# A mixture of experts on one core: one multiply per expert moved from VectorE to GpSimd, and the last step put in the form of the others

## The chip, the core and the metric

One core of one Trainium2 chip. A core has five engines with a queue of instructions each: TensorE (matmuls), VectorE and ScalarE (elementwise), GpSimd (elementwise, and here all gathers and scatters by index), SyncE (plain transfers). They meet at semaphores. The metric is the device time of one launch in microseconds. Before: 1417.36 us, the median of three runs (1417.08, 1417.36 and 1423.9).

## The reference

Cross attention with a residual, then a mixture of experts with a residual, over 32 x 256 = 8192 tokens of width 256. The change touches the experts alone:

```python
logits = xf @ router_w.T                       # E = 8 experts, K = 2 per token
topw, topi = jax.lax.top_k(softmax(logits), K)
order = jnp.lexsort((-fw, fe))                 # by expert, then by falling weight
keep = rank < capacity                         # capacity = 1280 tokens for each expert
disp = zeros(E, capacity + 1, D).at[se, pos].set(xf[st])[:, :capacity]
eo = einsum(silu(disp @ wg) * (disp @ wu), wd) # F = 1024
out = zeros_like(xf).at[st].add(eo[...] * weight)
```

So for each expert a list of 1280 token numbers has to be made, the rows gathered, a gated product of 256 x 1024 computed, and the weighted result added to the output rows.

## The kernel before, in words

The first half of the program is the attention, which the change leaves alone. The second half, `experts`, runs 8 experts with 5 steps each (`CHUNKS`), a step being 256 tokens in two halves of 128 (`CH` = 2); steps are numbered `nn` = 0 to 39, and `q` = 0 to 4 inside an expert. All products are made of three half-precision terms (high x high, low x high, high x low), so every operand exists as a high and a low tile.

**One step on TensorE** (`pair`, L1368): the up-products in four parts, each 24 matmuls into `ps_g` and `ps_u` (L1343); after two of them four transposes of the next step's tokens (`ps_z`, L1327) and the 48 matmuls of the down-product of the step before (`ps_y`, L1357), then the other two parts. ScalarE makes `sg` of `ps_g`, VectorE `hs` = `ps_u` x `sg`, ScalarE its high half `hh`, VectorE the low half `hl` (L1690). ScalarE turns `ps_y` into the weighted result `y` (L1443), GpSimd adds it to the output (L1235).

**The list of the next expert** is made meanwhile, in pieces between these (`select` on VectorE, `help_select` on TensorE). Ten rounds of counting find the weight of the last kept token, ranks give each token a slot, and the slot is split in a high part (20 values) and a low part (64 values). `hits` (L1576) is one where a token's high part is j; `rhs` (L1581) is `hits` times the token's number; `hot` (L1591) is one where the low part is p, in four groups of 16 token tiles with two buffers. TensorE multiplies `hot` and `rhs`, 16 small matmuls for each group (L1297), and the sums are the list; `gidx` and `sidx` (L1612, L1613) are the indices for gather and scatter.

For expert e + 1 VectorE makes `hits` and `rhs` in step q = 2 of expert e, at its first turn; TensorE runs the first group of slot matmuls in the same step, between the third and the fourth part of the up-products, and three more groups in step q = 3. For expert 0 the whole list is made ahead of the first step, and nothing stands beside it on TensorE.

**GpSimd's order** is written out (L1243): in step nn it gathers the tokens of step nn + 2 (two indirect DMAs, L1219), then scatters the result of step nn - 1 (two indirect DMAs, L1235). Each scatter waits for the one before to have landed, since both add to the same rows:

```python
if due(nn * 2 + c):
    pool.wait_ge(added, 32 * nn + 16 * c)
```

`y` of step nn - 1 comes from ScalarE late in step nn, so these scatters in fact run while TensorE is already in step nn + 1, and the gathers behind them later still.

**The end** has its own forms. `down_last` (L1399) multiplies the first six of eight hidden blocks for both halves before it waits for the last `hl`, and uses a bank for each half; `weigh_last` (L1488) makes each half of `y` as soon as its bank is ready; `scatter_last` (L1255) waits once for all earlier scatters and then issues both of its own.

**Weights**: SyncE loads those of a later expert in three pieces of 1 MB, each when ScalarE and VectorE have split the piece before (`wh` L1433, `wl` L1684); VectorE splits in steps 1, 3 and 3 (`LOW_AT`).

Of the kernel before, what the change touches and what calls it, by code (L numbers as in the profile page):

```python
# [19 lines left out]
P = 128  # L20
# [4 lines left out]
ALU = mybir.AluOpType  # L25
ACT = mybir.ActivationFunctionType
AX_X = mybir.AxisListType.X

B, S, D = 32, 256, 256
H, HD = 16, 16  # L30
N = B * S
E, F = 8, 1024
K = 2
CAP = int(1.25 * N / E)
T = N // P
# [3 lines left out]
FC = F // P  # L39
# [32 lines left out]
def due(n):  # L72

    return not isinstance(n, int) or n > 0
# [912 lines left out]
CH = 2  # L987
CHUNKS = SLOTS // CH
CS = CH * P
PAIRS = FC // 2  # L990
# [26 lines left out]
def experts(nc, dram, wsel, wts, ident, raw):  # L1017

    out_rows, rows = dram["out_rows"], dram["rows_flat"]
    with ExitStack() as es:  # L1020
# [127 lines left out]
        def later(e):  # L1148

            return not isinstance(e, int) or e + 1 < E  # L1150
# [34 lines left out]
        def _(pool):  # L1185
# [37 lines left out]
            def scatter(nn, par, ep, q):  # L1223
# [6 lines left out]
                for c in range(CH):  # L1230
                    t = q * CH + c
                    if due(nn * 2 + c):
# [3 lines left out]
                        out=out_rows, out_offset=bass.IndirectOffsetOnAxis(ap=sidx[ep][:, t:t + 1], axis=0),  # L1236
                        in_=y[par][:, c, :], in_offset=None, compute_op=ALU.add).then_inc(added, 16)

            pool.wait_ge(wts_in, 16)
            gather(0, 0, 0, 0, 0)  # L1240
            gather(1, 1, 0, 0, 1)

            def pair(j):  # L1243
                for k in range(2 * CHUNKS):
                    ep, q = k // CHUNKS, k % CHUNKS
                    nn, e = j * (2 * CHUNKS) + k, j * 2 + ep
                    if q < CHUNKS - 2:
                        gather(nn + 2, k % 2, e, ep, q + 2)
                    elif later(e):
                        gather(nn + 2, k % 2, e + 1, 1 - ep, q + 2 - CHUNKS)  # L1250
                    if due(nn):
                        q1 = (q - 1) % CHUNKS
                        scatter(nn - 1, (k - 1) % 2, ep if q else 1 - ep, q1)

            def scatter_last(nn, par, ep, q):  # L1255

                pool.wait_ge(added, 32 * nn)
                for c in range(CH):
                    t = q * CH + c
                    pool.wait_ge(y_done, nn + 1 + c)  # L1260
                    nc.gpsimd.indirect_dma_start(  # L1261
                        out=out_rows, out_offset=bass.IndirectOffsetOnAxis(ap=sidx[ep][:, t:t + 1], axis=0),
                        in_=y[par][:, c, :], in_offset=None, compute_op=ALU.add).then_inc(added, 16)

            all_pairs(pool, pair)
            scatter_last(E * CHUNKS - 1, 1, 1, CHUNKS - 1)
            pool.wait_ge(added, 32 * E * CHUNKS)

        @block.tensor
        def _(pe):  # L1270
# [125 lines left out]
                    help_now(2)  # L1396
                    up(nn, par, ep, 3)

            def down_last(nn, par, ep):  # L1399

                banks = (ps_y[par], ps_y[1 - par])
                early, late = range(0, FC - 2), range(FC - 2, FC)
                pe.wait_ge(y_done, nn - 1)
                for part in (early, late):
                    pe.wait_ge(hl_done, PAIRS * nn + (PAIRS if part is late else PAIRS - 1))
                    for c in range(CH):
                        if c and part is early:
                            pe.wait_ge(y_done, nn)
                        terms = [(hx, w, f) for f in part
                                 for hx, w in ((hh[par], wh[ep]), (hl[par], wh[ep]), (hh[par], wl[ep]))]  # L1410
                        for k, (hx, w, f) in enumerate(terms):
                            a = 2 * GW + f * D
                            last = nc.tensor.matmul(banks[c][:, 0:D], hx[:, f, c * P:(c + 1) * P], w[:, a:a + D],  # L1413
                                                    start=(part is early and k == 0),
                                                    stop=(part is late and k == len(terms) - 1))
                        if part is late:
                            last.then_inc(y_mm, 1)

            all_pairs(pe, pair)
            down_last(E * CHUNKS - 1, 1, 1)  # L1420

        @block.scalar
        def _(act):
# [61 lines left out]
                        if m == 2 and q < PREP and later(e):  # L1485
                            split_high(e + 1, 1 - ep, q)

            def weigh_last(nn, par):  # L1488

                act.wait_ge(wsc_done, nn + 1)  # L1490
                act.wait_ge(added, 32 * (nn - 1))
                for c in range(CH):
                    act.wait_ge(y_mm, nn + 1 + c)
                    nc.scalar.activation(y[par][:, c, :], ps_y[par if c == 0 else 1 - par][:, 0:D], ACT.Copy,
                                         scale=wsc[nn % 3][:, c, :]).then_inc(y_done, 1)

            all_pairs(act, pair)
            weigh_last(E * CHUNKS - 1, 1)

        @block.vector  # L1500
        def _(dve):
# [71 lines left out]
            def slot_hits(e):  # L1573

                dve.wait_ge(place, 7 * e + 6)
                nc.vector.tensor_tensor(hits[:], je_x[:].unsqueeze(2).to_broadcast([P, T, HI]),  # L1576
                                        slot_j[:].unsqueeze(1).to_broadcast([P, T, HI]), ALU.is_equal).then_inc(hits_done, 1)
                dve.wait_ge(hits_done, e + 1)
                if due(e):
                    dve.wait_ge(hot_used, OHG * e)  # L1580
                nc.vector.tensor_tensor(rhs[:], hits[:], tok_v[:].unsqueeze(2).to_broadcast([P, T, HI]),  # L1581
                                        ALU.mult).then_inc(rhs_done, 1)

            def hot_group(e, g):

                if g == 0:
# [202 lines left out]
```

## Time and profile before

| | us |
|---|---|
| median of three runs | 1417.36 |
| the profiled execution | 1423.9 |
| its span, first to last instruction | 1422.2 |
| TensorE busy | 1284.8 (90%) |
| VectorE busy | 991.6 (70%) |
| ScalarE busy | 735.0 (52%) |
| GpSimd busy | 506.8 (36%) |
| mean granted clock of TensorE | 0.952 |

Shares are means over the span. In the 40 slices of the profile, attention takes the first 18 or 19, a thin stretch follows while expert 0's list is made, and from slice 21 on TensorE stands at nine tenths or more to the end. What matters for the change is read from the stretch from 683 us on: the head up to 731, the steps up to 1395, and the tail.

### The profile page before, as it was taken

What the parts mean: (1) busy time and instruction counts of PE and PEld (TensorE: products, weight loads), DVE (VectorE), ACT (ScalarE), POOL (GpSimd) and SP (SyncE); (2) the same over time, 40 slices, a digit from 0 to 9 for tenths busy, and PEclk for the clock granted to TensorE, in tenths of its full rate; (3) what the DMA queues carried; (4) which work ended last, traced back from release to release, by engine and by line L of the source; (5) the groups of instructions that cost most, each with busy time, mean ns of one, the idle gap of its engine ahead of it and who ended that gap; (6) DMA issues with size and microseconds to landing.
All of it is one profiled execution on the core that took longest, in us unless ns stands there. A gap on an engine that the chain in (4) does not pass through costs nothing.

```text
span 1422.2 us, 34169 instructions
## 1 busy us (share of the span) xinstructions
PE 1284.8 (90%) x12560; PEld 969.4 (68%) x12560; DVE 991.6 (70%) x1818; ACT 735.0 (52%) x1242; POOL 506.8 (36%) x575
## 2 busy tenths in 40 slices
PE   3799999999999999985159999999999999999995
PEld 2455555666666666543048888888888888888885
DVE  1787777777777777735868677877777787776332
ACT  2477777777777777752114343443434344343332
POOL 5234444434444444312012334343333434334322
PEclk9899999999999999966559999999999999999998
DMA  3244455544455545434311323323232233311212
GB/s 109 78 106 132 126 140 141 141 136 141 140 141 141 141 134 140 112 107 126 72 53 49 94 32 90 64 61 91 60 90 43 57 94 63 93 31 31 43 24 23
DMA packets 156364, 131.25 MB, mean 92 GB/s; under 512 B 32736, under 2 KB 143200, under 8 KB 156256
## 3 DMA queue, kind: packets, MB, share of 16 engines
q1 hardware_dynamic: 139744, 107.67, 26.7%
q0 software_dynamic: 15360, 21.31, 9.1%
q8 instruction: 73, 1.20, 0.4%
q10 hardware_dynamic: 1152, 0.79, 0.2%
q14 instruction: 35, 0.29, 0.1%
HBM read 71.38 MB, written 28.70 MB: 70 GB/s over the span
## 4 chain that ended last, share of the span: by engine, by line
PE 47%; DVE 3%; DMA 1%; POOL 1%; issue 0%; ACT 0%; DVEq 0%; POOLq 0%; ACTq 0%
PE ps_g L1343 15%; PE ps_u L1343 14%; PE ps_y L1357 14%; PE ps_i L1297 1%; PE ps_z L1327 1%; DVE mask L1518 1%; DVE cnt L1523 1%; DVE wl L1643 1%; DMA got<-rows,gidx 0%; PE ps_y L1413 0%; DMA out_rows<-y,sidx 0%; DVE hot L1591 0%; POOL out_rows L1261 0%; DVE best L1532 0%; DVE cand L1535 0%
## 5 line engine op out<-in xcount | busy, mean ns | idle before, releaser
L918 DVE TENSOR_REDUCE mx<-ps_s 128x4 f32<-128x1024 f32 x256 | 312.3, 1220 | 115.0 <-PE ps_s L554 114.9
L1475 ACT ACTIVATE sg<-ps_g 128x512 f32<-128x512 f32 x160 | 95.4, 596 | 412.3 <-PE ps_u L1343 410.6
L748 ACT ACTIVATE pT<-ps_k 128x1024 f32<-128x1024 f32 x256 | 260.2, 1016 | 83.1 <-PE ps_k L569 82.7
L1235 POOL DMA_INDIRECT out_rows<-y,sidx x78 | 151.5, 1943 | 361.8 <-ACT y L1443 194.2
L1710 DVE SCALAR_TENSOR_TENSOR hs<-ps_u,sg 128x512 f32<-128x512 f32 x160 | 110.3, 689 | 136.7 <-ACT sg L1475 135.9
L1343 PE MATMUL ps_g<-zh,wh 128*128 128x256 f16 x640 | 175.8, 275 | 1.3 <-DVE zl L1666 1.3
L1343 PE MATMUL ps_g<-zh,wl 128*128 128x256 f16 x640 | 175.8, 275 | 0.0
L1343 PE MATMUL ps_g<-zl,wh 128*128 128x256 f16 x640 | 175.7, 275 | 0.0
L1343 PE MATMUL ps_u<-zh,wh 128*128 128x256 f16 x640 | 175.2, 274 | 0.0
L1343 PE MATMUL ps_u<-zl,wh 128*128 128x256 f16 x640 | 175.1, 274 | 0.0
L1343 PE MATMUL ps_u<-zh,wl 128*128 128x256 f16 x640 | 175.1, 274 | 0.0
L1357 PE MATMUL ps_y<-wh,hh 128*128 128x256 f16 x624 | 170.1, 273 | 0.0
L1357 PE MATMUL ps_y<-wl,hh 128*128 128x256 f16 x624 | 170.1, 273 | 0.0
L1357 PE MATMUL ps_y<-wh,hl 128*128 128x256 f16 x624 | 170.1, 273 | 0.0
L583 PE MATMUL ps_v<-pT,va 128*32 128x256 f32 x2048 | 141.3, 395 | 1.1 <-ACT pT L748 1.1
L1219 POOL DMA_INDIRECT got<-rows,gidx x80 | 92.9, 1161 | 119.9 <-DVE sidx L1613 75.9
L554 PE MATMUL ps_s<-ka,qa 48*128 48x256 f16 x1024 | 100.3, 274 | 16.0 <-DVE mx L918 8.0
L1690 DVE TENSOR_TENSOR hl<-hs,hh 128x512 f16<-128x512 f32 x160 | 109.3, 683 | 7.6 <-ACT hh L1464 7.0
L569 PE MATMUL ps_k<-qa,ka 49*128 49x256 f16 x1024 | 102.4, 279 | 12.1 <-ACT pT L748 9.5
L503 POOL TENSOR_TENSOR ve<-mv,eps_sb 128x2 f32<-128x2 f32 x32 | 6.2, 195 | 283.1 <-DVE mv L975 283.1
L1464 ACT CAST hh<-hs 128x512 f16<-128x512 f32 x160 | 98.3, 614 | 0.4 <-DVE hs L1710 0.4
L569 PEld LDWEIGHTS ps_k<-qa,ka 49*128 49x128 f16 x1024 | 29.5, 95 | 90.3 <-issue 45.2
(185 smaller groups left out, 2641.1 us busy)
## 6 DMA issues: line engine op xcount, KB each, us to landing
xt<-in_x SPq DMA_DIRECT2D x32, 256.0 KB, 4.1
cT<-in_ctx SPq DMA_DIRECT2D x32, 256.0 KB, 2.9
qa<-qh SPq DMA_DIRECT2D x128, 64.0 KB
ka<-kh SPq DMA_DIRECT2D x128, 64.0 KB, 2.6
xr<-in_x SPq DMA_DIRECT2D x32, 256.0 KB, 2.8
rb<-rinv SPq DMA_DIRECT2D x32, 256.0 KB
out_rows<-x SPq DMA_DIRECT2D x32, 256.0 KB, 2.3
rows<-zr SPq DMA_DIRECT2D x32, 256.0 KB, 2.5
```

The source lines that it names most:

```text
L554: last = nc.tensor.matmul(ps_s[:, a * 512 + c * S:a * 512 + (c + 1) * S], qa[rB][lo:lo + KROWS, t, c * P:(c + 1) * P], ka[rB][lo:lo + KROW ...
L569: last = nc.tensor.matmul(ps_k[:, a * 512 + c * S:a * 512 + (c + 1) * S], ka[rC][lo:lo + KROWS + 1, t, c * P:(c + 1) * P], qa[rC][lo:lo + ...
L583: last = nc.tensor.matmul(ps_v[g // 2][32 * j:32 * j + 32, (g % 2) * S:(g % 2 + 1) * S], va[:, rr, g % 2, c, value_slot(s), :], pT[:, (s / ...
L748: nc.scalar.activation(pT[:, t % NPT, :, :, :].rearrange("p a c q -> p (a c q)"), ps_k[:], ACT.Exp, scale=SM_SCALE / M_SCALE).then_inc(p_d ...
L918: nc.vector.tensor_reduce(mx[:, t // 4, :, :, t % 4].rearrange("p c a -> p a c"), ps_s[:].rearrange("p (a c k) -> p a c k", a=KC, c=TC), A ...
L1235: nc.gpsimd.indirect_dma_start(out=out_rows, out_offset=bass.IndirectOffsetOnAxis(ap=sidx[ep][:, t:t + 1], axis=0), in_=y[par][:, c, :], i ...
L1343: last = nc.tensor.matmul(bank[:, h * CS:(h + 1) * CS], w[:, a:a + P], zz[:, c, :], start=(k == 0), stop=(k == len(terms) - 1))
L1357: last = nc.tensor.matmul(ps_y[par][:, c * D:(c + 1) * D], hx[:, f, c * P:(c + 1) * P], w[:, a:a + D], start=(k == 0), stop=(k == len(term ...
L1464: nc.scalar.copy(hh[par][:, 2 * m:2 * m + 2, :], hs[m % 2][:]).then_inc(hh_done, 1)
L1475: nc.scalar.activation(sg[m % 2][:], ps_g[m % 2][:].rearrange("p (c q) -> p c q", c=2), ACT.Silu, scale=1.0 / (Z_SCALE * W_SCALE)).then_in ...
L1690: nc.vector.tensor_tensor(hl[par][:, 2 * m:2 * m + 2, :], hs[m % 2][:], hh[par][:, 2 * m:2 * m + 2, :], ALU.subtract).then_inc(hl_done, 1)
L1710: nc.vector.scalar_tensor_tensor(out=hs[m % 2][:], in0=ps_u[m % 2][:].rearrange("p (c q) -> p c q", c=2), scalar=H_SCALE / (Z_SCALE * W_SC ...
```

## The change

Three edits. `rhs` is computed by GpSimd instead of VectorE (`slot_values`): for expert 0 ahead of GpSimd's first gather, for expert e + 1 in step q = 2 of expert e, between that step's gathers and its scatter. `hits` gets a wait for the older `rhs`. The last step loses `down_last`, `weigh_last` and `scatter_last` and uses the forms of every other step.

```diff
+            def slot_values(e):
+
+                pool.wait_ge(hits_done, e + 1)
+                if due(e):
+                    pool.wait_ge(hot_used, OHG * e)
+                nc.gpsimd.tensor_tensor(rhs[:], hits[:], tok_v[:].unsqueeze(2).to_broadcast([P, T, HI]),
+                                        ALU.mult).then_inc(rhs_done, 1)
+
+            pool.wait_ge(cp, CONSTS)
+            slot_values(0)
             pool.wait_ge(wts_in, 16)
             gather(0, 0, 0, 0, 0)
...
                         gather(nn + 2, k % 2, e + 1, 1 - ep, q + 2 - CHUNKS)
+                    if q == 2 and later(e):
+                        slot_values(e + 1)
                     if due(nn):
                         q1 = (q - 1) % CHUNKS
                         scatter(nn - 1, (k - 1) % 2, ep if q else 1 - ep, q1)
...
             all_pairs(pool, pair)
-            scatter_last(E * CHUNKS - 1, 1, 1, CHUNKS - 1)
+            scatter(E * CHUNKS - 1, 1, 1, CHUNKS - 1)
             pool.wait_ge(added, 32 * E * CHUNKS)
...
             all_pairs(pe, pair)
-            down_last(E * CHUNKS - 1, 1, 1)
+            down(E * CHUNKS - 1, 1, 1)
...
             all_pairs(act, pair)
-            weigh_last(E * CHUNKS - 1, 1)
+            weigh(E * CHUNKS - 1, 1)
...
             def slot_hits(e):
 
                 dve.wait_ge(place, 7 * e + 6)
+                if due(e):
+                    dve.wait_ge(rhs_done, e)
                 nc.vector.tensor_tensor(hits[:], je_x[:].unsqueeze(2).to_broadcast([P, T, HI]),
                                         slot_j[:].unsqueeze(1).to_broadcast([P, T, HI]), ALU.is_equal).then_inc(hits_done, 1)
-                dve.wait_ge(hits_done, e + 1)
-                if due(e):
-                    dve.wait_ge(hot_used, OHG * e)
-                nc.vector.tensor_tensor(rhs[:], hits[:], tok_v[:].unsqueeze(2).to_broadcast([P, T, HI]),
-                                        ALU.mult).then_inc(rhs_done, 1)
```

GpSimd's queue from expert 0's second step to its third, before; a row is an instruction with the semaphores that it waits for, and the number behind a name is its buffer:

```order
L1219 DMA got1<-rows,gidx0 128x264
L1235 DMA out_rows<-y0,sidx0 8320x256 [waits y_done,zero_out]
L1235 DMA out_rows<-y0,sidx0 8320x256 [waits added]
L1219 DMA got0<-rows,gidx0 128x264 [waits z_mm,wsc_done]
L1219 DMA got0<-rows,gidx0 128x264
L1235 DMA out_rows<-y1,sidx0 8320x256 [waits y_done,added]
```

The same place after (`scatter` and `gather` keep their lines, the multiply is L1244 there):

```order
L1235 DMA out_rows<-y0,sidx0 8320x256 [waits y_done,zero_out]
L1235 DMA out_rows<-y0,sidx0 8320x256 [waits added]
L1219 DMA got0<-rows,gidx0 128x264 [waits z_mm,wsc_done]
L1219 DMA got0<-rows,gidx0 128x264
L1244 TENSOR_TENSOR rhs<-hits,tok_v 128x1280 [waits hot_used,hits_done]
L1235 DMA out_rows<-y1,sidx0 8320x256 [waits y_done,added]
```

The multiply stands behind a scatter, its second half and two gathers, and ahead of the next scatter.

VectorE in the same step, before:

```order
L1576 TENSOR_TENSOR hits<-je_x,slot_j 128x1280 [waits place]
L1581 TENSOR_TENSOR rhs<-hits,tok_v 128x1280 [waits hot_used,hits_done]
L1710 SCALAR_TENSOR_TENSOR hs1<-ps_u1,sg1 128x512 [waits hl_done,sg_done]
L1690 TENSOR_TENSOR hl0<-hs0,hh0 128x512 [waits hh_done]
L1591 TENSOR_TENSOR hot0<-slot_p,pe_x 128x1024 [waits hot_used,place]
```

And after, where `pe_x` has L1543 (L1570 before), `hits` L1551, `hs` L1679, `hl` L1659 and `hot` L1560:

```order
L1543 SCALAR_TENSOR_TENSOR pe_x<-tile_i,pos_i 128x64
L1551 TENSOR_TENSOR hits<-je_x,slot_j 128x1280 [waits rhs_done,place]
L1679 SCALAR_TENSOR_TENSOR hs1<-ps_u1,sg1 128x512 [waits hl_done,sg_done]
L1659 TENSOR_TENSOR hl0<-hs0,hh0 128x512 [waits hh_done]
L1560 TENSOR_TENSOR hot0<-slot_p,pe_x 128x1024 [waits hot_used,place]
```

The multiply is gone from the row, and everything behind it stands one place earlier.

GpSimd's last instructions, before:

```order
L1235 DMA out_rows<-y0,sidx1 8320x256 [waits y_done,added]
L1235 DMA out_rows<-y0,sidx1 8320x256 [waits added]
L1261 DMA out_rows<-y1,sidx1 8320x256 [waits y_done,added]
L1261 DMA out_rows<-y1,sidx1 8320x256 [waits y_done]
L1020 UNCONDITIONAL_BRANCH [waits added]
```

And after:

```order
L1235 DMA out_rows<-y0,sidx1 8320x256 [waits y_done,added]
L1235 DMA out_rows<-y0,sidx1 8320x256 [waits added]
L1235 DMA out_rows<-y1,sidx1 8320x256 [waits y_done,added]
L1235 DMA out_rows<-y1,sidx1 8320x256 [waits added]
L1020 UNCONDITIONAL_BRANCH [waits added]
```

The last scatter now waits for `added`, the landing of the one before it, instead of for its own half of `y`.

## Rows read from the trace of the kernel before

**Rows 1.** Table by stage: length, busy time (instructions) of each engine, clock, DMA.
```profile
683.00:731.00 48.00, 9.05 (x90) 6.67 (x91) 41.99 (x107) 7.48 (x6) 5.79 (x13) 0.50 0.20 61
745.00:1395.00 650.00, 649.77 (x6278) 579.60 (x6276) 456.12 (x902) 256.40 (x447) 234.20 (x150) 1.00 0.28 61
```

**Rows 2.** Timeline of VectorE, expert 0's list: start, length, instruction.
```profile
711.14 1.49 DVE L1581 TENSOR_TENSOR rhs<-hits,tok_v 128x1280 f16<-128x1280 f16 x1
712.55 4.76 DVE L1591 TENSOR_TENSOR hot<-slot_p,pe_x 128x1024 f16<-128x1024 f16 x4
```

**Rows 3.** Timeline of GpSimd, expert 0's third step (in brackets: idle before, releaser).
```profile
768.26 2.90 POOL L1235 DMA_INDIRECT out_rows<-y,sidx  x1 [15.02 <-ACT y L1443]
777.14 1.57 POOL L1235 DMA_INDIRECT out_rows<-y,sidx  x1 [5.98 <-DMA out_rows<-y,sidx]
779.01 1.02 POOL L1219 DMA_INDIRECT got<-rows,gidx  x1 [0.30 <-issue]
780.34 1.50 POOL L1219 DMA_INDIRECT got<-rows,gidx  x1 [0.30 <-issue]
```

**Rows 4.** Timeline of TensorE, first slot matmuls of lists 1, 2 and 7.
```profile
778.96 0.67 PE L1297 MATMUL ps_i<-rhs,hot 128*64 128x20 f16 x16
...
862.99 0.67 PE L1297 MATMUL ps_i<-rhs,hot 128*64 128x20 f16 x16
...
1283.63 0.67 PE L1297 MATMUL ps_i<-rhs,hot 128*64 128x20 f16 x16
```

**Rows 5.** Timeline of GpSimd and VectorE around list 2.
```profile
864.39 1.47 POOL L1219 DMA_INDIRECT got<-rows,gidx  x1 [0.30 <-issue]
...
864.94 1.22 DVE L1591 TENSOR_TENSOR hot<-slot_p,pe_x 128x1024 f16<-128x1024 f16 x1
```

**Rows 6.** Timeline of GpSimd around list 7.
```profile
1283.14 1.38 POOL L1219 DMA_INDIRECT got<-rows,gidx  x1 [0.30 <-issue]
```

**Rows 7.** Groups of GpSimd: form, count, busy us, mean ns, idle before.
```profile
L474 POOL TENSOR_TENSOR an<-u,rb 128x512 f32<-128x512 f32 x32 | 40.8, 1275 | 25.4 <-issue 12.2 <-DMA rb<-rinv 11.0 <-PE ps_p L615 2.1
...
L465 POOL TENSOR_TENSOR ql<-q,qh 128x512 f16<-128x512 f32 x32 | 37.0, 1157 | 76.8 <-DVE qh L925 76.8
...
L509 POOL TENSOR_TENSOR sh<-nm,rs 128x2 f32<-128x2 f32 x32 | 6.2, 195 | 4.6
```

**Rows 8.** Timeline of the head: TensorE twice, GpSimd's undisturbed gather.
```profile
713.91 2.07 PE L1297 MATMUL ps_i<-rhs,hot 128*64 128x20 f16 x32 [5.48 <-DVE hot L1591]
...
740.78 0.19 PE L1276 MATMUL ps_i<-cnt,ones 128*128 128x7 f16 x1 [3.03 <-DVE cnt L1523]
...
724.99 0.95 POOL L1219 DMA_INDIRECT got<-rows,gidx  x1 [0.30 <-issue]
```

**Rows 9.** Table by stage, two stretches of matmuls behind a wait.
```profile
730.19:733.11 2.92, 2.92 (x15) 2.11 (x16) 0.08 (x1) 0.00 (x0) 1.72 (x2) 0.51 0.72 242
740.83:746.75 5.92, 5.92 (x31) 4.21 (x32) 2.13 (x6) 0.60 (x2) 0.00 (x0) 0.50 0.01 3
```

**Rows 10.** Chain of waits at the tail: start, length, what.
```profile
1400.51 1.32 PE ps_u L1343 x12
...
1403.92 4.76 PE ps_y L1413 x42
...
1409.37 3.79 DMA out_rows<-y,sidx
...
1413.42 1.57 POOL out_rows L1261
...
1415.30 1.56 POOL out_rows L1261
```

**Rows 11.** Timeline of the tail: GpSimd, ScalarE, VectorE.
```profile
1404.59 1.77 POOL L1235 DMA_INDIRECT out_rows<-y,sidx  x1 [8.67 <-ACT y L1443]
...
1402.86 0.84 ACT L1443 ACTIVATE y<-ps_y,wsc 128x256 f32<-128x256 f32 x2
...
1404.24 0.69 DVE L1690 TENSOR_TENSOR hl<-hs,hh 128x512 f16<-128x512 f32 x1 [0.46 <-ACT hh L1464]
```

More of the change, by code:

```diff
@@ L1253, in pair @@
                         scatter(nn - 1, (k - 1) % 2, ep if q else 1 - ep, q1)
[L1255 to L1263, printed above, removed]
             all_pairs(pool, pair)
-            scatter_last(E * CHUNKS - 1, 1, 1, CHUNKS - 1)
+            scatter(E * CHUNKS - 1, 1, 1, CHUNKS - 1)
             pool.wait_ge(added, 32 * E * CHUNKS)
@@ L1397, in pair @@
                     up(nn, par, ep, 3)
[L1399 to L1417, printed above, removed]
             all_pairs(pe, pair)
-            down_last(E * CHUNKS - 1, 1, 1)
+            down(E * CHUNKS - 1, 1, 1)
         @block.scalar
@@ L1486, in pair @@
                             split_high(e + 1, 1 - ep, q)
[L1488 to L1495, printed above, removed]
             all_pairs(act, pair)
-            weigh_last(E * CHUNKS - 1, 1)
+            weigh(E * CHUNKS - 1, 1)
         @block.vector
```

## The prediction, made before the changed kernel was run

> **What bounds the kernel now.** Three views were read, in this order. First the table by stage [rows 1]: in the 650 us from 745 to 1395, TensorE is busy 649.77 us at the full granted clock (1.00, the 2.4 GHz level), while VectorE has 456 us and GpSimd 234 us of work there. So in that stretch any wait put into TensorE's stream is paid in full, and VectorE's work is worth nothing until TensorE waits for it. Around the stretch lie two places where TensorE does wait: the head, 683 to 731, with VectorE busy 42 of 48 us [rows 1], and the tail. Second, the timelines of GpSimd, VectorE and TensorE around the one product that moves, `rhs`. Third, the chain of waits at the tail, which ends in two scatters of GpSimd and not in TensorE.
>
> **The product inside an expert (7 times).** Taken off VectorE: one multiply of 1.49 us per expert [rows 2]. That by itself gives nothing, since TensorE has no wait for VectorE there. Put on GpSimd: the same 128x1280 multiply, third in the step's queue, behind what is already there. That queue is the point. In the third step of expert 0, GpSimd issues the first scatter at 768.26, waits for it to land, issues the second at 777.14, then the two gathers at 779.01 and 780.34, the last ending at 781.84 [rows 3]. The multiply can start only then. TensorE reads its result with the first slot matmul, at 778.96 [rows 4]. So the queue reaches the multiply 2.88 us after TensorE wants it done. The landing is slow where a 1 MB load of the next weights, started by the weight split just before, shares the DMA engines, and that comes again in the next experts: for expert 2's list the last gather ends at 864.39 + 1.47 = 865.86 and TensorE reads at 862.99, 2.87 us apart [rows 4, 5]. Six of the seven lists show 2.87 or 2.88. For expert 7's list no weights are left to load: 1283.14 + 1.38 = 1284.52 against 1283.63, 0.89 us [rows 4, 6].
>
> How long the multiply takes on GpSimd no row shows. The nearest: 128x512 with half-precision output takes 1.157 us, and all in single precision 1.275 us; two elements take 0.195 us [rows 7]. In proportion, 2.5 times these are 2.9 and 3.2 us; with 0.195 us as a fixed part, 0.2 + 1280 x (1.157 - 0.195)/510 = 2.6 us. The floor is VectorE's own 1.49 us; the ceiling is 4.2 us, the 2.9 and the 1.33 by which the issue of a scatter is stretched on GpSimd beside a weight split of VectorE (2.90 against 1.57 [rows 3]). I take 2.75, near the half-precision row. The Trainium skill's "GPSIMD Engine Reference" (section 3, performance versus the Vector engine) has two-input elementwise work about 1.96 times slower than on VectorE, and its section 4.1 says not to put it there; by that it would be 1.49 x 1.96 = 2.9 us, an estimate, and the sum would be 1 us higher.
>
> One stall is then: 2.87, less 0.5 because the second gather now runs beside a `hot` of VectorE (864.94 for 1.22 us [rows 5]) that will be waiting for TensorE instead, so that it takes the 0.95 us of an undisturbed one [rows 8]; plus 0.15 between two GpSimd instructions (up to 0.30 between its DMAs [rows 3]), plus 2.75, plus 0.15 for the semaphore: 5.4 us. For expert 7's list both gathers get shorter by 0.45: 0.89 - 0.9 + 0.3 + 2.75 = 3.0. Sum 6 x 5.4 + 3.0 = 35.4 us; one stall's bounds are 4.1 (multiply of 1.49) and 6.9 us (4.2), for the last 1.7 and 4.4.
>
> What queues behind: on TensorE the last quarter of the step's up-products, so all later work; on VectorE `hot` number 3 and the following `hs`, which wait for TensorE anyway; on GpSimd the next scatter, whose operand is a product that TensorE finishes later still. All moves back together, and what sets the queue's time (the scatter's operand, the weight split) is timed by TensorE, so the next expert meets the same 2.87 us. The new wait of `slot_hits` for the old product is met a whole expert earlier and costs nothing.
>
> **The clock after a stall.** When TensorE had waited 3.03 us for a count [rows 8], the granted clock stood at 0.50, the 1.2 GHz level, for the next 5.9 us of matmuls, and half of that, 3.0 us, was lost; from the start at 730.19 it stood there 2.9 us, 1.5 lost [rows 9]. The wait at the tail, from 1401.83 to 1403.92, lost nothing: 42 matmuls took 4.76 us behind it, as many as a full clock gives [rows 10]. Stalls of 5.4 us should pay between 1.5 and 3.0, 2.2 each; the one of 3.0 us nothing or 2.2, so 1.1. Sum 6 x 2.2 + 1.1 = 14.3 us (bounds 9 and 21).
>
> **The head.** Expert 0's multiply goes to GpSimd while VectorE begins the four `hot` tiles at once. Now: `rhs` starts behind `hits` at 711.14, four `hot` run from 712.55 to 717.31 [rows 2]. After: two `hot` fit from 711.1 to 713.5, then the two buffers are full until TensorE has used one, and TensorE needs `rhs`, at 711.2 + 2.75 + 0.15 = 714.1. Its first group of 16 takes 1.03 us (half of 2.07 [rows 8]), two more `hot` of 1.19: 717.5, that is 0.2 us later. With a multiply of 1.49 it would be 1.0 us earlier. VectorE and GpSimd do hold each other up, as the stretched issue showed. The Trainium skill's "SBUF — State Buffer" (who interferes with whom) makes it an exclusive lock between a VectorE instruction with two SBUF inputs and a GpSimd one that reads SBUF, whoever is first; by that the multiply would start behind both `hot` and end 2.4 us later. From the rows alone I take +1.0, between 0.2 and 0.2 + 2.4, the two `hot` that run beside it.
>
> **The tail.** The last down-product loses its split in two parts and two banks, and the last scatter issues its halves one after the other's landing. TensorE starts the first part at 1403.92 now, while the last `hl` is still being made; after the change all 48 matmuls wait for the last `hl`, 1404.24 + 0.69 + 0.14 = 1405.07, take 48 x 4.76/42 = 5.44 us, end at 1410.5; two `y` of 0.84 us together, done at 1411.4 [rows 10, 11]. That is hidden: the second scatter of the step before is issued at 1409.37 and lands 3.79 us later, at 1413.16, and the last scatters wait for it already [rows 10]. Cover 1.8 us. If the wait, now 1405.07 - 1401.83 = 3.2 us, drops the clock, 3.0 us go over the cover by 1.2. Not hidden: the two last issues are 1.88 us apart now (1413.42 and 1415.30); with a landing between them they are 4.05 apart, as 1409.37 to 1413.42, or 4.78, as 1404.59 to 1409.37 [rows 10, 11]. So +2.2 to +2.9, and to +4.1 with the clock: I take +3.0.
>
> **Sum.** 35.4 + 14.3 + 1.0 + 3.0 = 53.7 us on the profiled execution, which took 1423.9 us (span 1422.2 and 1.7 around it). That one was the slowest of three; the other two took 1417.08 and 1417.36, so the median is 6.5 below it. On the median: 1417.4 + 53.7 = 1471 us, 3.8% slower.
>
> **Rivals.**
> - A longer multiply: 4.2 us or more, if rows of 20 elements, or VectorE beside it, cost GpSimd that much. Stalls of 6.9 and 4.4, clock 7 x 2.5, head and tail 6: +69, 1487 us; at 5 us 1493. For it: the scatter issue stretched to 2.90. Against: VectorE stands still then, waiting for `hot` buffers.
> - The stalls shrink or come once. GpSimd starts the multiply beside the gathers' descriptor work, from 777.14 on, and ends it at 779.9: a wait of 1 us, no clock loss, 7 + 4 = +11, 1428 us; or the first stall sets GpSimd ahead for good: 5.4 + 2.2 + 4 = +12. Against the first: each gather starts 0.30 behind the end of what is ahead of it [rows 3], one by one. Against the second: all six equal lags.
> - The cover holds, so the kernel is not slower. The mechanism is GpSimd reaching the multiply before TensorE's read: it decides where the first scatter lands within 4.0 us (the one at the tail takes 3.79 [rows 10]) and the multiply takes no more than 2.0: landing 772.3, second issue 0.27 behind it to 774.1, gathers to 776.7, product at 779.0 against 778.96. Then only tail and head are left, 3.0 - 0.6, 1420 us. Against: the weight load stands beside that scatter in six of seven, and no GpSimd row is that fast.
> - A gain from VectorE's 1.49 us, 8 times: there is no VectorE wait between 745 and 1395 to shorten.
>
> **How the numbers follow.** Forecast 0.77; longer multiply 0.10; shrunken or single stalls 0.08; cover holds 0.04; a gain 0.01. The forecast's own bounds: 6 x 4.1 + 1.7 + 9 - 1.0 + 2.2 = +37 (1454), and 6 x 6.9 + 4.4 + 21 + 2.6 + 4.1 = +73 (1491). The range 1453 to 1490 holds it and a good part of the second case, and leaves out the third and fourth. About 0.5% (7 us) is what a measurement can tell from no change: slower 0.95, same 0.03, faster 0.02.
>
> **What would show it.** Seven TensorE waits in front of the first slot matmul of an expert's list, released by `rhs` on GpSimd, about 5.4 us in six and 3 in the last; GpSimd's `rhs` right behind the second gather, 2.75 us; TensorE's granted clock low for some microseconds behind each; the last two scatters 4 to 4.8 us apart with TensorE done 1 to 2 us before the first of them. It is wrong if `rhs` starts before the gathers, or if TensorE has no wait there.

## The result and the profile after

The changed kernel took 1468.7 us (median of four runs, 1464.47 to 1473.46) against 1420.6 us for the kernel before (four runs, 1417.08 to 1425.67): a ratio of 1.0337, with an interval from 1.0286 to 1.0387. The profiled execution took 1470.75 us, its span is 1469.0 us, the mean granted clock of TensorE 0.944.

The page's first part and its clock row, after:

```profile
PE 1300.4 (89%) x12560; PEld 978.5 (67%) x12560; DVE 992.4 (68%) x1810; ACT 734.6 (50%) x1242; POOL 519.9 (35%) x583
...
PEclk9899999999999999965599999999999999999998
```

TensorE has 15.6 us more of busy time with the same 12560 instructions: they ran slower. VectorE gave eight multiplies away and is busier by 0.8 us, which is taken up in the last section. The waits of TensorE between 745 and 1440, by line, releaser, sum, number and longest:

```profile
PE ps_i L1299 <- POOL rhs L1244: 30.0, 7, 5.2
```

Seven waits for the product stand where the trace before has none. They are not alike. The timeline of TensorE, the first slot matmul of each of the seven lists (start, length, instruction, idle before and releaser):

```profile
782.89 1.03 PE L1299 MATMUL ps_i<-rhs,hot 128*64 128x20 f16 x16 [5.24 <-POOL rhs L1244]
...
873.74 1.03 PE L1299 MATMUL ps_i<-rhs,hot 128*64 128x20 f16 x16 [5.23 <-POOL rhs L1244]
...
964.28 1.03 PE L1299 MATMUL ps_i<-rhs,hot 128*64 128x20 f16 x16 [3.78 <-POOL rhs L1244]
...
1055.00 0.67 PE L1299 MATMUL ps_i<-rhs,hot 128*64 128x20 f16 x16 [3.66 <-POOL rhs L1244]
...
1146.00 1.03 PE L1299 MATMUL ps_i<-rhs,hot 128*64 128x20 f16 x16 [5.23 <-POOL rhs L1244]
...
1236.45 0.79 PE L1299 MATMUL ps_i<-rhs,hot 128*64 128x20 f16 x16 [3.79 <-POOL rhs L1244]
...
1325.19 0.79 PE L1299 MATMUL ps_i<-rhs,hot 128*64 128x20 f16 x16 [3.03 <-POOL rhs L1244]
```

In lists 1, 2, 3 and 5 the 16 matmuls take 1.03 us instead of the 0.67 of [rows 4], the clock having already fallen; in lists 6 and 7 it falls while they run (0.79 us). GpSimd's timeline, first for list 1 (it answers to [rows 3]), then, for list 2 and for list 3, the second half of the scatter with VectorE's `hot` beside it and the second gather (for list 2 with VectorE's `hl`; that of list 3 stands in the last section):

```profile
766.89 2.91 POOL L1235 DMA_INDIRECT out_rows<-y,sidx  x1 [14.99 <-ACT y L1425]
775.86 1.69 POOL L1235 DMA_INDIRECT out_rows<-y,sidx  x1 [6.06 <-DMA out_rows<-y,sidx]
777.86 1.02 POOL L1219 DMA_INDIRECT got<-rows,gidx  x1 [0.30 <-issue]
779.18 1.29 POOL L1219 DMA_INDIRECT got<-rows,gidx  x1 [0.30 <-issue]
780.49 2.34 POOL L1244 TENSOR_TENSOR rhs<-hits,tok_v 128x1280 f16<-128x1280 f16 x1
...
865.75 1.22 DVE L1560 TENSOR_TENSOR hot<-slot_p,pe_x 128x1024 f16<-128x1024 f16 x1
865.86 2.55 POOL L1235 DMA_INDIRECT out_rows<-y,sidx  x1 [5.21 <-DMA out_rows<-y,sidx]
...
869.79 0.68 DVE L1659 TENSOR_TENSOR hl<-hs,hh 128x512 f16<-128x512 f32 x1
870.02 1.29 POOL L1219 DMA_INDIRECT got<-rows,gidx  x1 [0.30 <-issue]
...
957.70 1.57 POOL L1235 DMA_INDIRECT out_rows<-y,sidx  x1 [5.07 <-DMA out_rows<-y,sidx]
957.73 1.23 DVE L1560 TENSOR_TENSOR hot<-slot_p,pe_x 128x1024 f16<-128x1024 f16 x1
...
960.88 0.97 POOL L1219 DMA_INDIRECT got<-rows,gidx  x1 [0.31 <-issue]
```

The queue is as the prediction had it: scatter, landing, scatter, two gathers, multiply. The multiply takes 2.34 us and begins 0.02 us behind the gather. What varies is the second half of the scatter. In list 2 it starts 0.11 us behind a `hot` and takes 2.55 us; in list 3 it starts 0.03 us ahead of it and takes 1.57. That microsecond is most of the step from 5.23 to 3.78 us of wait; the second gather gives another 0.3 (1.29 us in list 2, where it starts 0.23 us behind an `hl` of VectorE; 0.97 in list 3, where it starts first). The three long waits agree to 0.01 us although the landings do not: in lists 1, 2 and 5 the second half starts 0.97, 0.11 and 0.33 us behind the `hot`, and each time it ends 1.44 or 1.45 us behind that `hot`'s end.

The clock behind the waits, in the table by stage (length; busy us and instructions of TensorE, its weight loads, VectorE, ScalarE, GpSimd; granted clock; DMA):

```profile
874.71:878.48 3.77, 3.77 (x20) 2.69 (x19) 1.36 (x2) 0.00 (x0) 0.00 (x0) 0.51 0.02 4
965.24:970.55 5.31, 5.31 (x28) 3.75 (x27) 1.36 (x2) 0.00 (x0) 0.00 (x0) 0.50 0.00 0
1448.50:1451.90 3.40, 3.40 (x19) 2.35 (x17) 0.00 (x0) 0.00 (x0) 1.00 (x1) 0.50 0.34 39
```

Behind the slot matmuls of lists 2 and 3 TensorE ran another 3.8 and 5.3 us at the 1.2 GHz level and lost half of that, 1.9 and 2.7 us. The third row is the last down-product, at the tail.

The head and the tail. First VectorE, GpSimd and TensorE for expert 0's list (answers to [rows 2, 8]), then pieces of the chain of waits at the end (answers to [rows 10]):

```profile
707.68 1.48 DVE L1551 TENSOR_TENSOR hits<-je_x,slot_j 128x1280 f16<-128x1280 f16 x1
709.08 6.89 DVE L1560 TENSOR_TENSOR hot<-slot_p,pe_x 128x1024 f16<-128x1024 f16 x4
709.32 3.18 POOL L1244 TENSOR_TENSOR rhs<-hits,tok_v 128x1280 f16<-128x1280 f16 x1 [26.40 <-DVE hits L1551]
712.55 2.11 PE L1299 MATMUL ps_i<-rhs,hot 128*64 128x20 f16 x32 [6.05 <-POOL rhs L1244]
```

```profile
1452.45 3.85 DMA out_rows<-y,sidx
...
1456.34 1.05 issue
1457.39 3.87 DMA out_rows<-y,sidx
...
1461.30 0.75 issue
1462.05 1.55 POOL out_rows L1235
```

The last two issues are 4.66 us apart, 1457.39 to 1462.05, where they were 1.88.

The two spans differ by 46.8 us. Cut at the same rows in both traces, this lies as follows: up to the end of expert 0's `hits`, 711.11 before and 709.16 after, -1.95 (the attention); from there to the first slot matmul +0.59; on to that of list 1 +5.29, the first wait; on to that of list 7, 504.67 before and 542.30 after, +37.63; to the last up-product +1.60; to the end +3.6 (the spans are given to a tenth of a microsecond). Of the 37.63 the waits of lists 2 to 7 are 24.72; the other 12.9 is put down to the clock, and so is the 1.60 behind list 7. The waits (30.0), the clock (14.5), the head (0.6) and the tail (3.6) make 48.7; the attention's -1.95 leaves the 46.8.

### The profile page after: what moved, and what is told of

The parts are those of the page before. It is cut to its first block, busy times and chain, and to the rows that moved or that the text cites. A ratio compares the mean times of both kernels' runs of the same rounds, so it can differ in the third digit from the quotient of the medians.

```text
span 1469.0 us, 34179 instructions
## 1 busy us (share of the span) xinstructions
PE 1300.4 (89%) x12560; PEld 978.5 (67%) x12560; DVE 992.4 (68%) x1810; ACT 734.6 (50%) x1242; POOL 519.9 (35%) x583
## 4 chain that ended last, share of the span: by engine, by line
PE 38%; DMA 5%; POOL 3%; issue 2%; ACT 2%; DVE 1%; POOLq 0%; DVEq 0%
PE ps_g L1345 12%; PE ps_u L1345 12%; PE ps_y L1359 11%; DMA out_rows<-y,sidx 4%; PE ps_i L1299 1%; POOL got L1219 1%; POOL rhs L1244 1%; PE ps_z L1329 1%; ACT wh L1415 1%; POOL out_rows L1235 1%; ACT hh L1446 1%; ACT y L1425 0%; DMA got<-rows,gidx 0%; ACT sg L1457 0%; DVE mask L1491 0%
## 5 line engine op out<-in xcount | busy, mean ns | idle before, releaser
L1679 DVE SCALAR_TENSOR_TENSOR hs<-ps_u,sg 128x512 f32<-128x512 f32 x160 | 110.3, 689 | 168.3 <-ACT sg L1457 167.5
L1345 PE MATMUL ps_g<-zh,wh 128*128 128x256 f16 x640 | 179.8, 281 | 1.3 <-DVE zl L1635 1.3
L1345 PE MATMUL ps_g<-zl,wh 128*128 128x256 f16 x640 | 179.8, 281 | 0.0
L1345 PE MATMUL ps_g<-zh,wl 128*128 128x256 f16 x640 | 179.8, 281 | 0.0
L1359 PE MATMUL ps_y<-wh,hh 128*128 128x256 f16 x640 | 175.4, 274 | 3.2 <-DVE hl L1659 3.2
L1359 PE MATMUL ps_y<-wl,hh 128*128 128x256 f16 x640 | 175.3, 274 | 0.0
L1359 PE MATMUL ps_y<-wh,hl 128*128 128x256 f16 x640 | 175.2, 274 | 0.0
L1659 DVE TENSOR_TENSOR hl<-hs,hh 128x512 f16<-128x512 f32 x160 | 117.8, 736 | 7.6 <-ACT hh L1446 7.0
L1219 POOL DMA_INDIRECT got<-rows,gidx x80 | 89.8, 1122 | 91.1 <-DVE sidx L1582 40.0
```

Source lines behind the costliest of these rows:

```text
L1219: nc.gpsimd.indirect_dma_start(out=got[par][:, c, :], out_offset=None, in_=rows, in_offset=bass.IndirectOffsetOnAxis(ap=gidx[ep][:, t:t + ...
L1345: last = nc.tensor.matmul(bank[:, h * CS:(h + 1) * CS], w[:, a:a + P], zz[:, c, :], start=(k == 0), stop=(k == len(terms) - 1))
L1359: last = nc.tensor.matmul(ps_y[par][:, c * D:(c + 1) * D], hx[:, f, c * P:(c + 1) * P], w[:, a:a + D], start=(k == 0), stop=(k == len(term ...
L1659: nc.vector.tensor_tensor(hl[par][:, 2 * m:2 * m + 2, :], hs[m % 2][:], hh[par][:, 2 * m:2 * m + 2, :], ALU.subtract).then_inc(hl_done, 1)
L1679: nc.vector.scalar_tensor_tensor(out=hs[m % 2][:], in0=ps_u[m % 2][:].rearrange("p (c q) -> p c q", c=2), scalar=H_SCALE / (Z_SCALE * W_SC ...
```

## The experiments

Each kernel is the changed one with the edit shown, if not said otherwise, and is compared with runs of the kernel before on the same chip; all ratios are to the kernel before, with their 95% interval.

### Which of the edits costs: e1 and e2

e1 keeps the multiply on GpSimd and puts `down_last`, `weigh_last` and `scatter_last` back:

```diff
-            scatter(E * CHUNKS - 1, 1, 1, CHUNKS - 1)
+            scatter_last(E * CHUNKS - 1, 1, 1, CHUNKS - 1)
...
-            down(E * CHUNKS - 1, 1, 1)
+            down_last(E * CHUNKS - 1, 1, 1)
```

> The multiply moves to GpSimd as in the change, the end keeps its special forms. Theory (the multiply is late by its place in GpSimd's queue, the end adds little): before + 44 to 46 us, about 1465 against 1420, seven TensorE waits for rhs of 3.0 to 5.3 us, sum 30 us; from TensorE's last up-product to the end of the span 20.4 us as before. Rival (the end carries much of the loss): under + 35 us.

Measured: 1464.5 us, ratio 1.0317 [1.0283, 1.0351], +45.6 us. The waits are 5.24, 5.22, 5.23, 3.78, 3.78, 5.22 and 3.03, together 31.5; the tail from the last up-product is 20.4 us, as before. Which lists get the short wait differs from the changed kernel's profile (lists 4, 5 here; 3, 4, 6 there).

e2 is the other half: the multiply stays on VectorE, the end is the plain one.

> The multiply stays on VectorE, only the end is changed. Theory: + 3.6 us, no TensorE wait inside the experts, from the last up-product to the end of the span 24.0 us instead of 20.4. The two last issues 4.7 us apart instead of 1.9. Rival (the late down-product itself is on the path): last y later than the landing of the scatter before it, and more than + 5 us.

Measured: 1424.1 us, ratio 1.0044 [1.0026, 1.0062], +5.2 us, above the expected 3.6, which lies just under the interval (3.7 to 8.8). In the trace the tail accounts for 3.2 us: 23.6 us from the last up-product to the end, against 20.4. TensorE waits for no product inside the experts. The end of the chain:

```profile
1401.32 3.78 DMA out_rows<-y,sidx
...
1405.89 3.78 DMA out_rows<-y,sidx
...
1410.46 1.56 POOL out_rows L1235
```

Here both issues stand 0.79 us behind a landing, 4.57 us apart. So the multiply on GpSimd costs some 46 us and the plain end 3 to 5; together they are the change.

### The multiply's length or its place in the queue: e3, e4 and e9

If GpSimd is simply too slow at this multiply, then any place on GpSimd costs; if the queue ahead of it is the point, then the same multiply costs nothing in another place. e3 puts it between the two halves of the scatter, where GpSimd waits for a landing anyway:

```diff
+                    if c == 1 and between is not None:
+                        between()
                     if due(nn * 2 + c):
...
-                        scatter(nn - 1, (k - 1) % 2, ep if q else 1 - ep, q1)
+                        scatter(nn - 1, (k - 1) % 2, ep if q else 1 - ep, q1,
+                                (lambda: slot_values(e + 1)) if q == 1 and later(e) else None)
```

> As the changed kernel, but GpSimd does the multiply between the two halves of the scatter that it stood behind, while the first half lands. Theory (place in the queue, behind a landing): no wait of TensorE for rhs inside the experts, + 4.2 us against before (0.6 at the head, 3.6 at the end), about 1424. Rival (the multiply itself is too slow on GpSimd, or it and VectorE hold each other up): waits of 1 to 3 us remain in each expert, + 12 to + 35.

Measured: 1423.8 us, ratio 1.0033 [1.0015, 1.0051], +4.9 us, about what tail and head cost in the changed kernel's trace (3.6 and 0.6). GpSimd and TensorE around list 1:

```profile
763.54 2.91 POOL L1237 DMA_INDIRECT out_rows<-y,sidx  x1 [14.68 <-ACT y L1426]
768.78 2.34 POOL L1246 TENSOR_TENSOR rhs<-hits,tok_v 128x1280 f16<-128x1280 f16 x1 [2.32 <-DVE hits L1552]
772.38 1.88 POOL L1237 DMA_INDIRECT out_rows<-y,sidx  x1 [1.26 <-DMA out_rows<-y,sidx]
...
774.24 0.67 PE L1300 MATMUL ps_i<-rhs,hot 128*64 128x20 f16 x16
```

The product is ready at 771.12, 3.1 us before TensorE reads it, with the same 2.34 us on the same engine.

e4 leaves the multiply where the change put it and lets the second half of a scatter go without waiting for the landing of the first (the two halves of a step add to different rows, since a token stands once in an expert's list):

```diff
-                    if due(nn * 2 + c):
-                        pool.wait_ge(added, 32 * nn + 16 * c)
+                    if c == 0 and due(nn):
+                        pool.wait_ge(added, 32 * nn)
```

> As the changed kernel, but a step's second scatter half no longer waits for its first half to land (an expert's rows are distinct). The multiply keeps its place behind the gathers. Theory: it starts some 4 us earlier, waits of TensorE 0 to 1 us, the end 3 us shorter than in the changed kernel: + 1 to + 6 us against before. Rival (what delays it is the time that GpSimd needs to write five sets of descriptors, not the landing): waits of over 2.5 us remain, + 20 us or more.

Measured: 1420.7 us, ratio 1.0020 [1.0003, 1.0037], +1.8 us. GpSimd's second half and its multiply, and TensorE's read, for list 1:

```profile
766.14 1.58 POOL L1235 DMA_INDIRECT out_rows<-y,sidx  x1 [0.30 <-PE ps_z L1329]
...
771.29 2.35 POOL L1244 TENSOR_TENSOR rhs<-hits,tok_v 128x1280 f16<-128x1280 f16 x1
...
773.69 0.26 PE L1299 MATMUL ps_i<-rhs,hot 128*64 128x20 f16 x3
```

The multiply ends at 773.64 and TensorE reads at 773.69, with no idle time in front: just in time. Taking the landing out of the queue took the loss of 45 us with it.

e9 puts the multiply ahead of the step's two gathers:

```diff
+                    if q == 2 and later(e):
+                        slot_values(e + 1)
                     if q < CHUNKS - 2:
...
-                    if q == 2 and later(e):
-                        slot_values(e + 1)
```

> As the changed kernel, but in step 2 GpSimd does the multiply ahead of that step's two gathers; it still stands behind the landing and the second scatter half. Theory (each thing ahead of the multiply in the queue adds its own time): waits shorter by the two gathers, 2.6 us: about 2.4 us where they were 5.2, 1.2 where 3.7, none for the last list, sum 9 to 12 us; the clock falls behind few of them; + 14 to + 20 against before. Rival (as when the read was moved: what is saved comes back as a wait for the gathers, now later): TensorE waits for gathered rows, + 30 or more.

Measured: 1443.3 us, ratio 1.0194 [1.0153, 1.0235], +25.6 us: more than the 14 to 20 expected. The trace accounts for about 23: 13.1 of waits, 5.6 of clock, 0.6 at the head and 3.4 at the end. The waits sum to 13.1 instead of 9 to 12, because the multiply, now right behind the second half of the scatter, is shown with 2.91 us, and the clock fell behind three of these waits of 2.3 to 2.6 us. List 2:

```profile
860.67 2.53 POOL L1235 DMA_INDIRECT out_rows<-y,sidx  x1 [5.22 <-DMA out_rows<-y,sidx]
862.66 2.91 POOL L1244 TENSOR_TENSOR rhs<-hits,tok_v 128x1280 f16<-128x1280 f16 x1
...
867.40:869.90 2.50, 2.50 (x14) 1.73 (x13) 0.30 (x2) 0.00 (x0) 1.02 (x1) 0.50 0.42 108
```

The two rows overlap (860.67 + 2.53 = 863.20), so part of the 2.91 may be time in which the multiply stood behind the scatter. Of the rival, a wait for the later gathers, there is one of 0.51 us, where the changed kernel has 0.27.

### The clock's share: e5

TensorE gets 50 matmuls of no use, whose results nobody reads, in front of its wait for the product:

```diff
+                    if due(e):
+                        pe.wait_ge(hits_done, e + 1)
+                        for _ in range(50):
+                            nc.tensor.matmul(ps_i[:, 352:480], tri[:], ones[:], start=True, stop=True)
                     pe.wait_ge(rhs_done, e + 1)
```

> As the changed kernel, but TensorE runs 50 idle matmuls of 128 columns on constants (some 3.2 to 4 us) ahead of its wait for each of lists 1 to 7, into columns that nothing reads. The multiply comes as late as before; only TensorE does not stand still. Theory (14.6 us of the loss are the lower clock behind the waits): granted clock 1.00 through all experts, each list costs its wait alone, about 30 + 1 us over seven lists, and the time is + 34 to + 37 against before instead of + 48. Rival (what follows a wait is slow for another reason, as hot tiles and hs made late): no less than + 45.

Measured: 1455.4 us, ratio 1.0279 [1.0246, 1.0312], +38.1 us, about 10 us less than the change. TensorE at list 1:

```profile
771.95 2.96 PE L1298 MATMUL ps_i<-ones,tri 128*128 128x128 f16 x50
...
777.34 0.67 PE L1303 MATMUL ps_i<-rhs,hot 128*64 128x20 f16 x16 [2.44 <-POOL rhs L1244]
```

From list 1's first slot matmul to list 7's (1311.67) are 534.33 us, 29.66 more than before. Six fillers are 17.76 and the waits that remain 9.60; 2.3 us are left for the clock, where the change has 12.9. So 10.6 us of that share go when TensorE works through most of the wait. It came a little above the expected 34 to 37, and two clock falls stayed: behind lists 2 and 5, whose remaining waits are 2.43 us, while the same 2.43 and 2.44 of lists 6 and 1 left the clock at 1.00.

### Reading later: e6

If TensorE's early read is the other side of the stall, then reading one turn later should cure it. `hot`, slot matmuls and indices go one turn later, the multiply stays:

```diff
-                elif ROUNDS + 4 <= n < ROUNDS + 4 + OHG:
-                    slot_sums(e, n - ROUNDS - 4)
+                elif ROUNDS + 5 <= n < ROUNDS + 5 + OHG:
+                    slot_sums(e, n - ROUNDS - 5)
```

> As the changed kernel with the multiply at the same place of GpSimd's queue, but the hot tiles, TensorE's slot matmuls and the indices each one turn later (the first slot matmuls behind the first part of the next step, 5.2 us later). Theory: the lateness of rhs (5.2 at most) is just covered, waits of 0 to 0.5 us; the indices come some 3 us later and the first gather of the next expert may be waited for up to 1 us; + 4 to + 9 against before. Rival: the waits move along and stay (the multiply or the queue waits for something that TensorE does behind): + 30 or more.

Measured: 1465.6 us, ratio 1.0354 [1.0312, 1.0397], +48 us. The expectation fell. TensorE's timeline, then its waits:

```profile
777.31 0.67 PE L1299 MATMUL ps_i<-rhs,hot 128*64 128x20 f16 x16
...
803.95 1.11 PE L1329 MATMUL ps_z<-ident,got 128*128 128x128 f32 x4 [4.95 <-DMA got<-rows,gidx]
...
PE ps_z L1329 <- DMA got<-rows,gidx: 29.9, 7, 5.0
```

The waits for the product are gone, and in their place stand seven for the next expert's first gathered rows, of nearly the same sum. With the indices one turn later, GpSimd's first gather of the new list (794.70) is released by VectorE's `sidx` and comes 5 us too late for the transposes. The chain from `hits` to the first gathered rows has no room for a whole turn; a smaller shift of the read was not tried.

### What sets the second half's issue: e8

Two theories for the short waits: that overlap with the second `hot` decides (then an earlier `hot` makes all waits short), or that the landing's time decides. e8 puts that `hot` ahead of `zl`:

```diff
+                        if m == 1 and q == 2:
+                            select_now(2)
                         if m == 1 and (q < CHUNKS - 1 or later(e)):
                             tokens_low(nn + 1, 1 - par)
-                        if m == 1:
+                        if m == 1 and q != 2:
                             select_now(2)
```

> As the changed kernel, but in step 2 VectorE makes the second hot tile right behind the first, ahead of zl, so that it is done before GpSimd issues the second scatter half. Theory (the waits of 5.2 and of 3.7 us differ because GpSimd's issue takes 2.3 to 2.6 us when hot started first and 1.6 when it did not): all waits 3.7 to 3.8 us, the last 3.0 or less, sum 25 to 26 instead of 30 us; 4 to 8 us faster than the changed kernel. Rival (the two lengths come from the landing of the first half): a mix of 5.2 and 3.7 as before.

Measured: 1463.2 us, ratio 1.0348 [1.0313, 1.0383]. The waits are 5.24, 4.30, 5.23, 4.31, 4.31, 4.31 and 2.43, together 30.1 and not 25 to 26; the expectation missed. The second half of the scatter, lists 1 and 2:

```profile
765.69 1.57 POOL L1235 DMA_INDIRECT out_rows<-y,sidx  x1 [6.13 <-DMA out_rows<-y,sidx]
...
856.57 1.89 POOL L1235 DMA_INDIRECT out_rows<-y,sidx  x1 [5.28 <-DMA out_rows<-y,sidx]
```

List 1 has the short issue and still the long wait: its landing came 0.85 us later. List 2 has the early landing, and the issue 0.3 us longer, behind the moved `hot`. Their waits differ by 0.94, and the traces show the missing 0.4 at the second gather, where VectorE's `hl` comes in: in list 1 the gather starts 0.20 us behind an `hl` and takes 1.34 us, in list 2 it starts 0.36 us ahead of one, takes 0.97, and the `hl` stands. It is so in every list 1 to 6 of this run, of e1 and of the changed kernel: a gather that starts behind the `hl` goes with a wait of 5.22 to 5.24 us, one that starts ahead of it with 4.31 or less. So landing, `hot` and `hl` all act. What makes the landing itself come about a microsecond earlier or later from expert to expert is not settled.

### What VectorE's saved time is worth, and a version that gains: e7, e10 and e11

All three keep the special end and let the second half of a scatter go without the landing, as e4. e7 is the kernel before with that alone, e10 has the multiply on GpSimd as well, and e11 is e7 without the semaphore increments that follow a wait in `scatter`:

```diff
                 pool.wait_ge(y_done, nn + 1)
-                alone(pool)
...
                     if c == 0 and due(nn):
                         pool.wait_ge(added, 32 * nn)
-                        alone(pool)
```

> The kernel before (multiply on VectorE, special end), but a step's second scatter half does not wait for its first half to land. Theory: nothing changes inside the experts; at the end the scatter of step 38 no longer holds up the last one: from the last up-product to the end of the span 16 to 17 us instead of 20.4, so 3 to 4.5 us faster than before (ratio 0.997). Rival (the last landing is set by the last y alone): no change.

> The multiply on GpSimd, a step's second scatter half not waiting for its first, and the special end of the kernel before. Theory: no wait of TensorE over 0.2 us inside the experts; the head 0.6 us longer, VectorE's saved 1.49 us per expert worth nothing; 0.5 to 1.5 us slower than the same scatters with the multiply on VectorE, and 0 to 3 us faster than before. Rival (VectorE's time counts once GpSimd is in time): 5 us or more faster than before.

> The kernel before with the second scatter half not waiting for its first, and without the increment of an unused semaphore that GpSimd does between a scatter's wait and its issue. Theory (the increment makes the wait an instruction of its own and costs 0.75 us between release and issue, where a wait carried by the DMA itself costs 0.27): every scatter issued 0.27 to 0.35 us behind its release, from the last up-product to the end of the span 17.3 us instead of 20.4: 3 us faster than before (ratio 0.998). Rival: the 0.75 us stay.

Measured: e7 1415.5 us, ratio 0.9992 [0.9973, 1.0010]; its tail is 17.7 us instead of 20.4 and not the 16 to 17 expected, and a gain in time is not shown. e10 1416.3 us, ratio 0.9995 [0.9977, 1.0012]: with the stall cured, moving the multiply is worth nothing that can be measured. e11 1415.1 us, ratio 0.9978 [0.9961, 0.9994]: the only version whose interval lies under 1, by about 0.2% (it was timed on another chip than e7, so the two are not compared with each other). A scatter of e11 leaves 0.28 us behind its operand (done at 1396.15, issued at 1396.43); in e7 it is 0.89 (1396.11 and 1397.00), of which 0.75 lie behind the increment. Its tail is 18.6 us and not the 17.3 expected: behind the wait of 2.1 us for the last `hl` its clock fell. The stage table of the last down-product:

```profile
1396.37:1403.45 7.08, 7.07 (x48) 5.46 (x48) 0.69 (x1) 0.76 (x2) 3.11 (x2) 0.76 0.34 39
```

## Why the prediction came out as it did

The forecast was +53.7 us, 1471 us; the runs show +48 at 1468.7, and the traces +46.8 between two spans. Point by point:

- **The place.** The reading that GpSimd's queue, with a landing in its middle, makes TensorE wait was right, and e3 and e4 show it: the same multiply costs nothing where the queue is shorter. All seven waits stand at the first slot matmul and are released by `rhs`.
- **The stalls, 35.4 us predicted, 30.0 measured.** Three terms were mis-sized. The multiply took 2.35 us, not 2.75: the fixed part of 0.2 us had given 2.6, the proportion 2.9. The estimate by the Trainium skill's "GPSIMD Engine Reference" (section 3, performance versus the Vector engine) was 2.9 as well, from a factor of about 1.96; the factor measured here is 2.35 / 1.49 = 1.58, and that decides. Between the last gather and the multiply are 0.02 us, not 0.15: the 0.30 of [rows 3] lies ahead of a DMA, not of a multiply. And the six equal lags were misread as the queue's own time: in the trace before, all six second halves are issued 0.11 to 1.09 us behind the same `hot` and end 1.44 to 1.47 us behind its end, although the idle time for the landing in front of them varies from 5.01 to 5.98 us. After the change three of six start ahead of the `hot`, by 0.03 to 0.16 us, and are through in 1.57 us. Three of six waits came out at 3.7 to 3.8, the others at 5.2, close to the 5.4. With the measured multiply and gap the seven would sum to 35.4 - 7 x 0.53 = 31.7; the three short ones take 3.4 from that, and the other four add 1.7, since the second gather took 1.29 us in lists 1, 2 and 5, and not the 0.95 counted on, and the first one 2.00 us in list 7, where it starts behind a `hot`.
- **The clock, 14.3 us predicted, about 14.5 measured** (12.9 among the experts, 1.6 behind list 7). The mechanism held, and e5 shows it for 10.6 of the 12.9. That the sum came so near is in part luck: 2.2 us for each stall was the middle between two rows, and the stretches at the 1.2 GHz level lasted from 3.4 us (behind list 1's wait of 5.24) to 6.3 (behind list 3's of 3.78). One premise did not hold: that a wait of 2.1 us "lost nothing" is true of the row in the trace before, but no rule. In e11 and e10 the clock fell behind the same wait, and e9 and e5 have it both ways at 2.3 to 2.4 us. At the tail even 3.17 us has it both ways: the clock fell behind it in the changed kernel, e3, e6 and e8, and stayed at 1.00 in e2, e4, e5 and e9.
- **The head, +1.0 predicted, +0.6 measured.** Two effects work against each other: the multiply is 0.4 us shorter than counted, and VectorE and GpSimd hold each other up. The Trainium skill's "SBUF — State Buffer" (who interferes with whom) says that one of the two has the shared port for its whole instruction. The trace agrees in kind: the multiply beside the first `hot` took 3.18 us instead of 2.35, and the second `hot` then stood until the multiply was through, so that the four took 6.89 us instead of 4.76. But the multiply waited for one `hot` and not for two, so the 2.4 us that the prediction worked out from it came out as 0.8.
- **The tail, +3.0 predicted, +3.6 measured.** The landing between the two issues is there: 4.66 instead of 1.88, +2.8. The cover shrank, as feared, from 1.8 us to 0.2: the wait for the last `hl` was 3.17 us, the clock fell for 3.4 us behind it, and `y` was done at 1456.11 with the landing at 1456.30. It held, so the +1.2 did not come. What was missed is that `scatter`, unlike `scatter_last`, has a semaphore increment between its wait and its issue: the first of the two last issues stands 1.09 us behind the landing, and not 0.27, which gives +0.8. About 0.5 of it is that increment (0.79 in e2, where the same code runs); why it is 0.3 more in the changed kernel, and in e3, e5, e6, e8 and e9 as well, is open.
- **The rivals.** A longer multiply and a single stall did not come. GpSimd reaches the multiply in time where the queue is changed (e3, e4), not in the change itself. The gain from VectorE's 1.49 us did not come even with the stall cured (e10).

In sum: -5.4 for the stalls, +0.2 for the clock, -0.4 for the head and +0.6 for the tail take the 53.7 to 48.7.

## What to carry to other kernels

Before an operation is moved to an engine with spare time, look at what is queued ahead of it there at the hour when the reader wants it, not at the engine's busy share: GpSimd was busy 36% here, and the operation came 3 to 5 us late because a wait for a DMA stood in front of it. Price a stall of TensorE together with the matmuls that run at the low clock behind it: here 30 us of waiting brought another 15. When a stall is cured by moving the reader, follow the reader's own product to who waits for that (e6).

## What the runs showed of the hardware that was not expected

The multiply freed no time on VectorE. Eight multiplies of 1.49 us are 11.9 us, and the busy time went from 991.6 to 992.4. Part of the reason stands in the groups of VectorE, `hl` between 745 and 1395 before and between 745 and 1440 after, and in the timeline of list 3:

```profile
L1690 DVE TENSOR_TENSOR hl<-hs,hh 128x512 f16<-128x512 f32 x156 | 106.6, 683 | 7.1 <-ACT hh L1464 6.5
...
L1659 DVE TENSOR_TENSOR hl<-hs,hh 128x512 f16<-128x512 f32 x156 | 115.1, 738 | 7.1 <-ACT hh L1446 6.5
...
961.77 3.02 DVE L1659 TENSOR_TENSOR hl<-hs,hh 128x512 f16<-128x512 f32 x1
961.88 2.35 POOL L1244 TENSOR_TENSOR rhs<-hits,tok_v 128x1280 f16<-128x1280 f16 x1
```

An `hl` of 0.68 us that meets the multiply takes 3.02 and ends 0.56 us behind it; the multiply keeps its 2.35. The `hl` cost 8.5 us in all and the four `hot` of the head 2.1, so 10.6 of the 11.9 came back as standing still. In e10 it is the `hot` that meets the multiply: 28 of them take 52.0 us instead of 34.1.

An order by a tenth of a microsecond decided a microsecond: the scatter's issue took 1.57 us when it started 0.03 us ahead of a `hot`, and 2.55 when it started 0.11 us behind one. And a wait of GpSimd followed by a semaphore increment put the issue of the DMA 0.89 us behind the end of `y` in e7, 0.75 of them after the increment; without the increment, in e11, it was 0.28.

Open: what moves the first scatter's landing by about a microsecond between experts, which waits of 2.1 to 3.2 us let the clock fall, and the 0.3 us between the two issues of e2 and of the changed kernel's tail.
